# Attention tile ends over six steps, and output rows finished in place by one VectorE pass

### What does this kernel compute?

```python
def _layernorm(x): m = mean(x); v = var(x); return (x - m) / sqrt(v + eps)

def _L0_attn_ref(x, Wq, Wk, Wv, Wo):
    q, k, v = x @ Wq, x @ Wk, x @ Wv
    scores = einsum('bsd,btd->bst', q, k)             # causal mask: t <= s
    attn = softmax(where(causal, -max, scores) * 1024 ** -0.5)
    return einsum('bst,btv->bsv', attn, v) @ Wo

def _L0_ffn_ref(x, ...):
    h = x
    for blk in range(3):
        y = _qlora_linear(h, ...[2 * blk])            # h @ dequant(q).T + bias + (h @ la.T) @ lb.T
        y = gelu(_layernorm(y, gamma[blk], beta[blk]))
        h = _qlora_linear(y, ...[2 * blk + 1]) + h
    return h

x = x + _layernorm(_L0_attn_ref(_layernorm(x), Wq, Wk, Wv, Wo))
x = x + _layernorm(_L0_ffn_ref(_layernorm(x), ...))
```

### Which lines change?

In the attention the copy of the finished product now comes first in ScalarE's step, ahead of the layer norm of earlier tiles, and the later stages are moved apart: ScalarE's first square root goes from step 1 to 2 after the tile's end, VectorE's residual from 2 to 3, ScalarE's second root from 2 to 4, VectorE's normalised copy from 3 to 5, the transposes and their copy from 4 to 6. The first five copies of the network's first product are put into other steps between them. In the network ScalarE subtracts the mean as it copies a row tile out, and one VectorE pass per row tile, for both halves, multiplies by the deviation's reciprocal, adds the residual and writes in place; the store reads from there, GpSimd only issues the stores, and the next residual load waits for the pass, not for a store. `ROWS` is the order (0,0) (0,1) (1,0) (0,2) (0,3) (1,1) (1,2) (1,3) of half and row tile, and `row_done` counts in it.

```diff
@@ sync: load of the residual @@
                     else:
-                        q.wait_ge(d_out[e][t % 2], 16 * (2 * g + 1))
+                        q.wait_ge(v_o, row_done(g, e, t - 2))
                     q.dma_start(out=sl(xt[e], t % 2, 1024), in_=x2s[row0:row0 + 128, :]).then_inc(d_xt[e][t % 2], 16)
...
@@ gpsimd @@
                 def store_out(gg, e, t):
...
-                                in_=sl(xt[e], t % 2, 1024)).then_inc(d_out[e][t % 2], 16)
+                                in_=sl(hTf[e], t, 1024)).then_inc(d_out[e][t % 2], 16)
...
-                            if m == 1 and b == 0 and gg:
-                                g.wait_ge(v_o, 8 * gg)
-                                store_out(gg - 1, 1, 3)
+                            if m < 2 and b == 0 and gg:
+                                g.wait_ge(v_o, row_done(gg - 1, 1, 2 + m))
+                                store_out(gg - 1, 1, 2 + m)
...
-                    for t in range(4):
-                        f = cf(gg, 0, t)
-                        row = sl(hTf[0], t, 1024)
-                        dst = sl(xt[0], t % 2, 1024)
-                        g.wait_ge(a_rs3, f + 1)
-                        g.tensor_scalar(out=row, in0=row, scalar1=rs1[:, f % 4:f % 4 + 1],
-                                        scalar2=mr1[:, f % 4:f % 4 + 1], op0=ALU.mult, op1=ALU.add).then_inc(g_o, 1)
-                        g.wait_ge(g_o, 8 * gg + 2 * t + 1)
-                        g.wait_ge(d_xt[0][t % 2], 16 * (2 * gg + t // 2 + 1))
-                        g.tensor_tensor(out=dst, in0=row, in1=dst, op=ALU.add).then_inc(g_o, 1)
-                        g.wait_ge(g_o, 8 * gg + 2 * t + 2)
-                        store_out(gg, 0, t)
-                    for t in range(3):
-                        g.wait_ge(v_o, 8 * gg + 2 * t + 2)
-                        store_out(gg, 1, t)
+                    for e, t in ROWS[:6]:
+                        g.wait_ge(v_o, row_done(gg, e, t))
+                        store_out(gg, e, t)
...
@@ vector @@
-                    if s - 2 in ends_at:
-                        n = ends_at[s - 2]
+                    if s - 3 in ends_at:
+                        n = ends_at[s - 3]
                         x2 = sl(xr, n % 2, 1024)
...
-                    if s - 3 in ends_at:
-                        n = ends_at[s - 3]
+                    if s - 5 in ends_at:
+                        n = ends_at[s - 5]
...
-                def row_out(g, t):
...
+                def row_out(g, e, t):
+                    f = cf(g, e, t)
+                    row = sl(hTf[e], t, 1024)
                     v.wait_ge(a_rs3, f + 1)
-                    v.tensor_scalar(out=row, in0=row, scalar1=col(rs1, f), scalar2=col(mr1, f), op0=ALU.mult,
-                                    op1=ALU.add).then_inc(v_o, 1)
-                    v.wait_ge(v_o, 8 * g + 2 * t + 1)
-                    v.wait_ge(d_xt[1][t % 2], 16 * (2 * g + t // 2 + 1))
-                    v.tensor_tensor(out=dst, in0=row, in1=dst, op=ALU.add).then_inc(v_o, 1)
+                    v.wait_ge(d_xt[e][t % 2], 16 * (2 * g + t // 2 + 1))
+                    v.scalar_tensor_tensor(out=row, in0=row, scalar=col(rs1, f), in1=sl(xt[e], t % 2, 1024),
+                                           op0=ALU.mult, op1=ALU.add).then_inc(v_o, 1)
...
                             row_stats(g, 1, 0)
-                            for ss in range(1, 4):
-                                row_stats(g, 1, ss)
-                                row_out(g, ss - 1)
-                row_out(NP - 1, 3)
+                            row_out(g, 0, 0)
+                            row_out(g, 0, 1)
+                            row_stats(g, 1, 1)
+                            row_out(g, 1, 0)
+                            row_out(g, 0, 2)
+                            row_stats(g, 1, 2)
+                            row_out(g, 0, 3)
+                            row_out(g, 1, 1)
+                            row_stats(g, 1, 3)
...
@@ scalar @@
                         if g:
                             a.wait_ge(p_f, cf(g - 1, 0, 3) + 1)
-                            for i in range(2):
-                                a.wait_ge(d_out[0][i], 16 * 2 * g)
+                            a.wait_ge(v_o, row_done(g - 1, 0, 3))
...
-                    if s - 1 in ends_at:
-                        n = ends_at[s - 1]
+                    if s in ends_at:
+                        n = ends_at[s]
+                        a.wait_ge(p_av, final[n] + 1)
+                        if n >= 2:
+                            a.wait_ge(v_x2, n - 1)
+                        a.copy(out=sl(xr, 2 + n % 2, 1024), in_=AV1[:]).then_inc(a_raw, 1)
+                    if s - 2 in ends_at:
+                        n = ends_at[s - 2]
...
-                    if s - 2 in ends_at:
-                        n = ends_at[s - 2]
+                    if s - 4 in ends_at:
+                        n = ends_at[s - 4]
                         k = n % 4
                         a.wait_ge(v_s2, n + 1)
                         rstd_of(mv2[:, 2 * k + 1:2 * k + 2], epst[:], col(rs2, n)).then_inc(a_rs2, 1)
-                    if s in ends_at:
-
-                        n = ends_at[s]
-                        a.wait_ge(p_av, final[n] + 1)
-                        if n >= 2:
-                            a.wait_ge(v_x2, n - 1)
-                        a.copy(out=sl(xr, 2 + n % 2, 1024), in_=AV1[:]).then_inc(a_raw, 1)
-                    if s - 4 in ends_at:
-                        n = ends_at[s - 4]
+                    if s - 6 in ends_at:
+                        n = ends_at[s - 6]
...
-                    a.copy(out=sl(hTf[e], ss, 1024), in_=FP[f % 3][:]).then_inc(a_fo, 1)
+                    a.activation(out=sl(hTf[e], ss, 1024), in_=FP[f % 3][:], func=AF.Identity, bias=col(nmf, f),
+                                 scale=1.0).then_inc(a_fo, 1)
```

More of the change, by code:

```diff
@@ L83, in build @@
     NK = len(tile_of)
-    NSTEP = NK + LV + 5
+    NSTEP = NK + LV + 7
     ends_at = {final[n] + LV: n for n in range(NT)}
@@ L132, in build @@
                 u += 1
-        if s - 4 in ends_at:
-            pt_x2[ends_at[s - 4]] = y
+        if s - 6 in ends_at:
+            pt_x2[ends_at[s - 6]] = y
             y += 1
@@ L159, in cf, with row_done @@
         return (g * 2 + e) * 4 + t
+    ROWS = [(0, 0), (0, 1), (1, 0), (0, 2), (0, 3), (1, 1), (1, 2), (1, 3)]
+    def row_done(g, e, t):
+        return 8 * g + ROWS.index((e, t)) + 1
     def ln_ffn(g, b, e):
@@ L207, in build @@
         a_y, a_rstd, a_g, a_hb, a_fo, a_rs3 = (sem(n) for n in ("a_y", "a_rstd", "a_g", "a_hb", "a_fo", "a_rs3"))
-        g_tw, g_sq, g_hb, g_o = (sem(n) for n in ("g_tw", "g_sq", "g_hb", "g_o"))
+        g_tw, g_sq, g_hb = (sem(n) for n in ("g_tw", "g_sq", "g_hb"))
         p_pq, p_pt, p_vp, p_av = (sem(n) for n in ("p_pq", "p_pt", "p_vp", "p_av"))
@@ L434, in _ @@
                     load_x2(g, 0, 3)
+                    load_x2(g, 1, 2)
                     if g + 1 < NP:
                         load_h(g + 1, 1)
-                    load_x2(g, 1, 2)
                     load_x2(g, 1, 3)
@@ L539, in _ @@
                                 round_h(gg, b, m)
-                    for t in range(4):
-                        f = cf(gg, 0, t)
-                        row = sl(hTf[0], t, 1024)
-                        dst = sl(xt[0], t % 2, 1024)
-                        g.wait_ge(a_rs3, f + 1)
-                        g.tensor_scalar(out=row, in0=row, scalar1=rs1[:, f % 4:f % 4 + 1],
-                                        scalar2=mr1[:, f % 4:f % 4 + 1], op0=ALU.mult, op1=ALU.add).then_inc(g_o, 1)
-                        g.wait_ge(g_o, 8 * gg + 2 * t + 1)
-                        g.wait_ge(d_xt[0][t % 2], 16 * (2 * gg + t // 2 + 1))
-                        g.tensor_tensor(out=dst, in0=row, in1=dst, op=ALU.add).then_inc(g_o, 1)
-                        g.wait_ge(g_o, 8 * gg + 2 * t + 2)
-                        store_out(gg, 0, t)
-                    for t in range(3):
-                        g.wait_ge(v_o, 8 * gg + 2 * t + 2)
-                        store_out(gg, 1, t)
-                g.wait_ge(v_o, 8 * NP)
-                store_out(NP - 1, 1, 3)
+                    for e, t in ROWS[:6]:
+                        g.wait_ge(v_o, row_done(gg, e, t))
+                        store_out(gg, e, t)
+                for e, t in ROWS[6:]:
+                    g.wait_ge(v_o, row_done(NP - 1, e, t))
+                    store_out(NP - 1, e, t)
                 for e in range(2):
@@ L708, in _ @@
                                      rhs=lab[p0:p0 + R, 1024:1536], start=True, stop=True).then_inc(p_pq, 1)
-                    if s - 4 in ends_at and ends_at[s - 4] < NT - 2:
-                        turn(ends_at[s - 4])
+                    if s - 6 in ends_at and ends_at[s - 6] < NT - 2:
+                        turn(ends_at[s - 6])
                 def free1(u):
@@ L759, in lin1 @@
                         if g == 0 and b == 0 and e == 0:
```

(46 more changed lines are left out.)

### Where does the old version spend its time?

How to read it: one execution, slowest core, us unless ns; L and a number is a source line. 1 busy time by engine, 2 the same in 40 slices (tenths; PEclk the granted TensorE clock), 3 DMA queues, 4 the chain that set the end, 5 groups by cost and what they waited for, 6 DMA issues and landing times.

```text
span 1812.3 us, 29316 instructions; the slowest of 8 cores (1797.0 to 1812.3 us)
## 1 busy us (share of the span) xinstructions
PE 1616.0 (89%) x8816; PEld 774.1 (43%) x8816; DVE 1026.0 (57%) x1817; ACT 822.1 (45%) x1437; POOL 687.0 (38%) x780
## 2 busy tenths in 40 slices
PE   5899899999989989999969999799977999889994
PEld 2454455545444444444434444344433444434442
DVE  1675534444766665667755448464474554844666
ACT  4472314435444433434565446255443454544553
POOL 0000000004785876776604333534334343443334
PEclk9899999999999999999989999899988999999997
DMA  8592201205675775767863001500023000410004
GB/s 233 162 258 70 82 1 42 76 18 152 212 212 153 215 230 157 223 210 216 226 204 116 1 1 48 185 1 1 1 105 128 1 1 24 143 67 1 1 24 163
DMA packets 71670, 197.75 MB, mean 109 GB/s; under 512 B 15072, under 2 KB 15456, under 8 KB 71520
## 3 DMA queue, kind: packets, MB, share of 16 engines
q1 hardware_dynamic: 35808, 98.17, 17.1%
q0 software_dynamic: 31104, 80.94, 15.1%
q10 hardware_dynamic: 4608, 16.78, 3.3%
HBM read 142.46 MB, written 54.53 MB: 109 GB/s over the span
## 4 chain that ended last, share of the span: by engine, by line
PE 55%; DVE 17%; DMA 11%; issue 9%; POOL 4%; ACT 3%; DVEq 1%; ACTq 0%; SPq 0%; POOLq 0%
PE AV L695 8%; PE PQf L752 7%; PE PQf L775 5%; PE AV L618 5%; PE PQf L659 4%; PE AV L659 4%; PE AV L752 4%; DVE yA L1007 3%; PE AV L775 3%; PE PQf L650 2%; DMA sct<-scT 2%; DVE xr L998 2%; PE AV L650 2%; DMA wfs<-wst 2%; DVE xr L1007 2%
## 5 line engine op out<-in xcount | busy, mean ns | idle before, releaser
L695 PE MATMUL AV<-RK,ptr 128*128 128x512 bf16 x1056 | 264.2, 393 | 30.0 <-ACT xr L1210 29.1
L445 POOL DMA_DIRECT2D qwt<-qwT x96 | 58.4, 609 | 422.8 <-PE AV L695 422.8
L517 POOL TENSOR_TENSOR gTA<-yA 128x512 bf16<-128x512 f32 x96 | 99.6, 1040 | 233.2 <-ACT yA L1161 233.1
L517 POOL TENSOR_TENSOR gTB<-xr 128x512 bf16<-128x512 f32 x96 | 114.8, 1203 | 111.8 <-DVE xr L998 111.8
L695 PEld LDWEIGHTS AV<-RK,ptr 128*128 128x128 bf16 x1056 | 99.4, 100 | 131.6 <-issue 45.6
L1188 ACT COPY ptr<-PT 128x512 bf16<-128x512 bf16 (+3 forms) x144 | 77.9, 541 | 164.9 <-PE PT L684 164.7
L488 POOL TENSOR_TENSOR tw<-tw,sct 128x512 f32<-128x512 f32 x96 | 128.6, 1339 | 49.7 <-DMA sct<-scT 39.2
L752 PE MATMUL PQf<-hTbA,RK 128*128 128x512 bf16 x512 | 128.8, 400 | 3.5 <-ACT hTfB L1256 3.5
L659 PE MATMUL PQf<-RK,qT 128*128 128x512 bf16 (+2 forms) x528 | 124.6, 379 | 5.7 <-DVE qT L894 5.7
L998 DVE TENSOR_SCALAR xr<-PQf,b1c 128x512 f32<-128x512 f32 x64 | 47.3, 743 | 133.4 <-PE PQf L752 133.4
L752 PE MATMUL PQf<-hTbB,RK 128*128 128x512 bf16 x512 | 120.9, 379 | 0.0
(11 more groups left out here) (199 smaller groups left out, 3182.5 us busy)
## 6 DMA issues: line engine op xcount, KB each, us to landing
qwt<-qwT POOLq DMA_DIRECT2D x96, 256.0 KB, 4.9
sct<-scT POOLq DMA_DIRECT2D x96, 256.0 KB, 5.7
xr<-x ACTq DMA_DIRECT2D x32, 512.0 KB, 5.2
xr<-x SPq DMA_DIRECT2D x32, 512.0 KB, 5.8
x2s<-xr SPq DMA_DIRECT2D x32, 512.0 KB, 4.0
wfs<-wst POOLq DMA_DIRECT2D x48, 256.0 KB, 5.6
RK<-wfs SPq DMA_DIRECT2D x6, 2048.0 KB, 17.4
h0s<-x2nT SPq DMA_DIRECT2D x32, 256.0 KB, 5.4
```

The lines of the kernel that those rows point to most:

```text
L517: g.tensor_tensor(out=sl(gT[e], m, 512), in0=ya, in1=ya, op=ALU.mult).then_inc(g_sq, 1)
L695: mm = t.matmul(AV1[:, h * 512:(h + 1) * 512], lhsT=ptr[:, (k % 2) * 512 + b * 128:(k % 2) * 512 + (b + 1) * 128], rhs=val(c, b, h), start ...
```

### How fast was the old version?

| what | value |
| --- | --- |
| time, median of 3 runs | 1813.99 us (1810.3 to 1814.41) |
| profiled execution, its own time | 1813.86 us |
| its span | 1812.3 us (cores 1797.0 to 1812.3) |
| PE busy | 1616.0 us (89%) |
| DVE busy | 1026.0 us (57%) |
| ACT busy | 822.1 us (45%) |
| POOL busy | 687.0 us (38%) |
| attention, 235 to 915 us: PE busy, granted clock | 626.16 of 680 us, 0.98 |
| turn of two sweeps, 1345 to 1400 us: PE busy, granted clock | 40.33 of 55 us, 0.84 |
| end, 1780 to 1813 us: PE busy, granted clock | 12.41 of 33 us, 0.71 |

### What did the forecast say?

The prediction took TensorE, busy for 89% of the span, to bound the kernel. Its terms summed as 25 + 5 + 20 + 10 + 6 = 66 us, so 1814 - 66 = 1748 us, range 1725 to 1782 us.

### Faster or slower?

Run time went down by 4.4%.

The kernel takes 1734.03 us (median of 4 runs) against 1812.14 us; the ratio is 0.9559, with a 95% interval of 0.9532 to 0.9587, so about 80 us are gone.

A forecast was written before the change was run, and what follows sets the result against it.

The forecast's parts named there:

- The attention's reason: Attention: ScalarE takes the earlier tile's layer norm, with a wait for VectorE's statistics, ahead of the copy and next exponential.
- The first lever: Attention: putting the copy out of AV1 in front in ScalarE's step, forecast together with later stages; 25 us for both.
- The attention's size: Attention: 25 us back of TensorE's 40 us of waits, 27.1 for the copy out of AV1 and 13.1 for exponentials.
- some more possible: Whole kernel: further gain beyond the summed 66 us, from a clock that drops less; no size given.
- The feared limit: Attention: weight rebuilding in the same steps may hold some of the rest of the 40 us of waits; no size.
- The step into the network: Passage from attention to network: about 5 us gained, as one of four TensorE waits for GpSimd's squares lies there.
- The turns of the sweeps: Network: three waits for squares, some 28 us, come from rows waiting for a store and reload of `xt`; 20 us gained.
- The waits for `loB`: Network: TensorE's 12.8 us of these waits come while GpSimd's row passes run beside VectorE; 10 us gained.
- The end: Kernel's end: the last row pass waits 4.07 us for its residual; one pass per row and early residuals save 6 us.
- its three terms: Network: 20 us at the turns of the sweeps, 10 us of `loB` waits and 6 us at the end.

### Why was the prediction right, and where its terms were off?

The forecast was 1748 us in a range of 1725 to 1782; 1734.03 us was measured. The main cause of the gain is that in the attention a tile's layer norms are spread over more steps, so that ScalarE no longer stands for VectorE's statistics with TensorE's next work behind it: the spread alone, without the copy in front and without the network's edits, brought the kernel to a ratio of 0.975, some 45 of the 80 us. The network's edits alone, the in-place rows and the freed loads, gave some 31 us.

- *The attention's reason.* The forecast named ScalarE's order: the layer norm of an earlier tile stands ahead of the copy out of AV1, so the copy in front and the later stages bring back 25 of 40 us of waits. The first lever is worth nothing: with only the copy moved ahead the ratio was 0.9999 (0.9977 to 1.0021). TensorE's wait for the copy fell from 29.1 to 3.0 us, and its wait for exponentials rose from 16.1 to 34.2. With the stages apart, putting the copy in front added nothing either (1768.6 us with it, 1769.81 without). So the place of the copy was not the cause, but the stop ahead of it: ScalarE waited 96.9 + 78.2 us over the span for two statistics of VectorE, and the stop fell on whatever came next in its order, the copy in one kernel and the exponentials in the other. With the stages apart and the copy left behind them, these waits were 10.2 + 20.1 us. The Trainium skill, page "PSUM — Partial Sum Buffer", section "Engine vs sequencer instructions", calls the queues of ScalarE, VectorE and GpSimd strictly first in, first out; these runs agree with it.
- *The attention's size.* This was the mis-sized term: 25 us forecast, some 44 measured with the attention's edits alone (1768.6 us, ratio 0.9757). From the attention's first product to the network's the time fell from 719.6 to 672.1 us. TensorE's waits there fell from 63.1 to 30.5 us, by 32.6, not counting the 5.4 us ahead of the network's first product that the next point names. And the product with the values ran at a mean of 381 ns where it was 393 (1025 of its 1056 matmuls are recorded after the change); over 1056 matmuls I estimate that at 12.7 us. The forecast left slower matmuls out of the sum, as "some more possible". It can be seen at a single place: after a wait of 5.85 us eight such matmuls took 3.29 us, while undisturbed ones take 1.89. Over the attention the granted clock rose from 0.97 to 0.99 of full speed. The feared limit, the rebuilding of weights in the same steps, took back little: 3.4 us of waits for it, where there were 2.1.
- *The step into the network.* Some 5 us were forecast and nothing came. Before, TensorE waited 4.7 us for squares and 2.0 for a normalised tile there; after, it waited 5.4 us for the network's first input and 3.0 for a normalised tile. In the last tiles VectorE stands 9.79 us for a tile of x, a load that was on the chain of waits for 17.71 us before and for 16.70 after.
- *The turns of the sweeps.* 20 us were forecast, for a loop in which VectorE's last rows wait for a store and a reload of their residual. TensorE's waits for the first squares fell by 17.3 us, from 33.1 to 15.8; 4.7 of that lie at the step into the network, so 12.6 at the turns. The loop was a part and not the whole: in a kernel with only the network's edits (1780.99 us), tying the loads to the stores again cost some 10 us by the ratios and 16 on the mean of the eight cores of the profiled executions, and 5 of these 16 lay behind the last product, not at a turn. What remains at a turn can be followed in the kernel after the change. First the sync queue, then VectorE, GpSimd and TensorE (start, duration, instruction, idle before):

```profile
1303.38 0.37 SPq L400 DMA_DIRECT2D hTbB<-h0s  x1
1303.84 0.48 SPq L430 DMA_DIRECT2D xtB<-x2s  x1
...
1315.86 1.28 DVE L1041 SCALAR_TENSOR_TENSOR hTfB<-hTfB,rs,xtB 128x1024 f32<-128x1024 f32 x1 [8.37 <-DMA xtB<-x2s]
...
1317.70 0.60 POOL L531 DMA_DIRECT2D out<-hTfB  x1 [6.89 <-DVE hTfB L1041]
1318.32 3.03 POOL L523 TENSOR_TENSOR gTA<-yA 128x512 bf16<-128x512 f32 x3
...
1319.90 3.62 PE L747 MATMUL PQf<-hTbA,RK 128*128 128x512 bf16 x8 [6.42 <-POOL gTA L523]
```

  The last residual stands in the sync queue behind the next sweep's input, which the program lets go only after the sweep's last product. It is issued at 1303.84 us and the row pass starts 12 us later, after 8.37 us of waiting; the store of that row waits for the pass, and the store stands in GpSimd's queue ahead of the squares: the same fault as in the attention, a stop passed on in order. No run took this apart, so how much the place in the queue costs and how much the load itself is not shown.
- *The waits for `loB`.* 10 us were forecast, and the waits fell from 12.8 to 2.7. The mechanism is shown: two of these VectorE passes took 4.03 us beside GpSimd's row passes and 1.42 without. But it did not carry the network's gain: with only the network's edits, but GpSimd still finishing the rows of e = 0, in place and with free loads, all 12.8 us of these waits were back and the kernel took 1783.8 us against 1780.99 without that (0.9835 against 0.9827; 6.3 us on the mean of the eight cores). The Trainium skill, page "SBUF — State Buffer", section "SBUF: two separate sides", says that a VectorE instruction with two inputs in SBUF and a GpSimd instruction that reads SBUF exclude each other; the 4.03 us agree, as 1.42 us and the GpSimd pass of 2.53 us that ran beside them make 3.95.
- *The end.* 6 us were forecast, 3.3 came. The forecast took the 4.07 us for the wait of the last row pass; it was that of the row before, and the last waited 0.17 us. After the change the last one waits 2.75 us for its residual.
- *Luck.* The attention's edits gave some 44 us where the terms for it and for the step into the network were 25 + 5, and the network's edits some 31 where its three terms were 36, so errors of opposite sign partly cancel in the sum. The 36 comes near the 31 only partly for the reasons stated: GpSimd's passes with all their `loB` waits are worth some 2 to 6 us, the loop of store and reload some 10 to 16, and the rest no run has assigned to a term. And the attention's gain came although half of its reason was wrong, since the copy in front and the later stages were forecast as one term.
- *Open.* How the network's 31 us divide is known only in part: the freed loads some 10 to 16, GpSimd's passes some 2 to 6. The rest goes with what both of those runs kept: rows finished and stored in place with one VectorE pass for e = 1, the next sweep's first copies free of the stores, and the residual load of the third row of e = 1 issued ahead of the next sweep's input for that half and no longer behind it, an edit that "The change" does not mention. No run took these away alone.

### What carries over to other kernels?

When one engine stands at the head of an in-order queue for another engine's result, moving the work that suffers ahead of it only chooses another victim; give the stop more distance, so that the result is there when the queue comes to it. A wait that is listed against one producer should be followed to what that producer stood for. And a wait of some microseconds on TensorE should be priced with the slower matmuls behind it: here an estimated 12.7 us came on top of 32.6 us of waits.

### What did the runs show that was not expected?

- A wait for a single copy vanished from the list of waits, 26 us of it, with no change in time (ratio 0.9999, 0.9977 to 1.0021): 18 us of it reappeared under another name. A shorter line in the list of waits is no gain until the span says so.
- Keeping 59 us of GpSimd passes (19.2 + 40.0), with all the `loB` waits that they cause, made the network's edits some 1.5 us worse by the ratios, which the intervals do not tell from nothing, and 6.3 us on the mean of the eight profiled cores.
- The slowest cores alone can mislead: for the loads tied to the stores, two profiled executions differed by 6.7 us on their slowest cores and by 16.0 on the mean of all eight.
